# Issuing the radial network's third layer ahead of all four message sums in a graph kernel's TensorE step

## Chip, cores and metric

One core of one Trainium2 chip runs the whole program. The metric is the device time of one execution in microseconds, the median of several.

## What is computed

Two graph layers over 12,500 nodes and 200,000 edges that are sorted by destination, each with a residual and a layer norm. The stage that matters here covers the first layer (graph attention) and, in its shadow, the edge weights of the second:

```python
e = a_src[src] + a_dst[dst]; e = where(e > 0, e, 0.2 * e)
alpha = exp(e - e_max[dst])
msg = h[src] * alpha[:, :, None]
agg = segment_sum(msg, dst)              # per node, with sum(alpha) as divisor
...
h = silu(edge_attr @ fc_w1 * c1)         # radial network, per edge
h = silu(h @ fc_w2 * c2)
w = h @ fc_w3 * c2                       # 256 weights per edge, used by layer two
```

## The kernel before

The program has a setup and four stages one after the other: A (attention over edges, with the radial network), B (nodes), C (second layer over edges), D (nodes). Edges are cut into 1664 tiles of 128. Stage A takes them in 416 groups of 4 tiles (GROUP = 4), and its buffers have 4 slots (TURN = 4). Each engine has a function `step_a(g, s, there)` of its own, which `steps` calls for each g: some steps are written out, the rest run in a loop whose body holds four steps. Engines meet through counting semaphores alone, and each engine takes its instructions in the order in which they are written. A step works on several groups at once, as in a software pipeline.

What one step g of stage A does on each engine, in order:

- **TensorE** (PE, L827 to L878): `sums(0)` and `sums(1)` of group g-2 (L846), `third_layer()` of group g-3 (L836), the load of four block numbers (L854, through a helper), `sums(2)` and `sums(3)` (L846), the second radial layer (L861), the first one (L865), the look-up of the destinations' logits (L870), the transposes of the one-hot matrices (L877). `sums(k)` multiplies the one-hot matrix of tile k with its 260 columns of messages; it is one fp32 matmul, which the trace shows as two weight loads and two passes.
- **VectorE** (DVE, L1135 to L1202): `message(0)`, `message(1)`, `message(2)` (L1143), a reduction of the logits (L1162), a half silu (L1139), L1172, `add_up(0)` (L1151), L1075, `message(3)`, L1182, `add_up(1)`, a half silu for the second layer (L1139, counted by `s_h2`), `add_up(2)`, L1193, `add_up(3)`, and the one-hot matrices of a later group (L1198). `add_up(k)` adds the sums of tile k from PSUM to the node block's row in SBUF.
- **ScalarE** (ACT, L641 to L678): half of the third layer's results out of PSUM (`radial_weights(0)`: L648 twice, L650), the exp of the attention logits (L660, which waits for L1193), the other half (`radial_weights(1)`, counted by `s_wev`), index conversion, two tanh, the copy of the transposes.
- **GpSimd** (POOL, L529 to L536): four indirect DMAs (L534), each of which gathers the rows of one tile four groups after the one whose slot it takes; it waits until the sums of that tile are done (`s_agg`).
- **SyncE** (L389 to L408) issues the stage's other transfers.

`sums(k)` writes one of two PSUM banks, and so waits for the add of the tile two before it; `t` counts tiles, `s_acc` counts finished adds:

```python
t = GROUP * (g - 2) + k
wait(pe, s_msg, t + 1)     # message(k) is in the buffer
wait(pe, s_acc, t - 1)     # add_up of tile t-2 is done: PSUM bank 2 + k % 2 is free
```

`third_layer()` writes banks 4 and 5 and waits for the second layer's half silu of its group (`s_h2`, made a step earlier) and for ScalarE to have emptied both banks (`s_wev`, complete with the last L650 of the step before).

Of the kernel before, what the change touches and what calls it, by code (L numbers as in the profile page):

```python
# [56 lines left out]
def wait(eng, s, value):  # L57

    if not (isinstance(value, int) and value <= 0):
        eng.wait_ge(s, value)  # L60
# [9 lines left out]
def landed(g, slot, dmas=1):  # L70

    return dmas * (16 // TURN * g + 16 - 16 // TURN * slot)
# [16 lines left out]
def bass_gat_equivariant_kernel(nc, x, xT, edges_sd, window_ends, ea8, ea4, W, WT, att_src, att_dst, bias, skip_W,  # L89
# [28 lines left out]
    with ExitStack() as ctx:  # L118
# [208 lines left out]
        def numbers(eng, row, at, n, below):  # L327

            return nc.values_load_multi_w_load_instructions(row[:, ds(at, n)], engines=(eng.engine,), min_val=0,
                                                            max_val=below - 1,  # L330
                                                            skip_runtime_bounds_check_because=IN_RANGE)[1]
# [426 lines left out]
        def _(pe):  # L758
# [68 lines left out]
            def step_a(g, s, there):  # L827
                n, m, p, o = (s + 1) % TURN, (s - 1) % TURN, (s - 2) % TURN, (s - 3) % TURN

                def third_layer():  # L830

                    wait(pe, s_h2, g - 2)
                    wait(pe, s_wev, 6 * (g - 3))
                    for k in range(2):
                        for i in range(2):
                            last = mm(PS[:, 4 + i, k * D:(k + 1) * D],  # L836
                                      h2[i * MUL:(i + 1) * MUL, o % 2, k * P:(k + 1) * P],
                                      fc3[i * MUL:(i + 1) * MUL, :], start=True, stop=True)
                            if k == 1:
                                last.then_inc(s_f3, 1)  # L840

                def sums(k):
                    t = GROUP * (g - 2) + k
                    wait(pe, s_msg, t + 1)
                    wait(pe, s_acc, t - 1)
                    mm(PS[:, 2 + k % 2, 0:HW], oh[:, p, k, :], hg[:, p, k, :], start=True, stop=True).then_inc(s_agg, 1)  # L846

                if there(g - 2):
                    sums(0)
                    sums(1)  # L850
                if there(g - 3):
                    third_layer()
                if there(g):
                    b = numbers(pe, block_row, g * GROUP, GROUP, NB)  # L854
                if there(g - 2):
                    sums(2)
                    sums(3)
                if there(g - 1):
                    wait(pe, s_h1, g)
                    wait(pe, s_h2, g - 1)  # L860
                    mm(PS[:, 7, 0:2 * P], fc2[:, :], h1[:, m % 2, :], start=True, stop=True).then_inc(s_f2, 1)  # L861
                if there(g + 1):
                    wait(pe, s_ea[n], landed(g + 1, n))
                    wait(pe, s_h1, g + 1)
                    mm(PS[:, 6, 0:2 * P], fc1[:, :], eat[0:2 * NBAS, n, :], start=True, stop=True).then_inc(s_f1, 1)  # L865
                if there(g):
                    wait(pe, s_ots, g + 1)
                    wait(pe, s_z, 5 * (g - 1) + 1)
                    for k in range(GROUP):
                        last = mm(PS[:, 1, k * 6 * H:(k + 1) * 6 * H], ots[:, s, k, :],  # L870
                                  ac3[:, ds(b[k], 1), :, :].rearrange("p o i j -> p (o i j)"), start=True, stop=True)
                    last.then_inc(s_ad, 1)
                if there(g + 1):
                    wait(pe, s_oh, g + 2)
                    wait(pe, s_ots, g + 1)
                    for k in range(GROUP):
                        last = nc.tensor.transpose(otp[:, k, :], oh[:, n, k, :].bitcast(BF16)[:, 1::2], ident_b[:, :])  # L877
                    last.then_inc(s_otp, 1)  # L878

            steps(pe, NG, 1, 3, step_a)  # L880


# [530 lines left out]
```

## Time and profile before

| | us |
|---|---|
| median of 3 runs | 6677.67 |
| lowest, highest | 6675.81, 6677.92 |
| the profiled execution's own time | 6677.67 |
| span of its trace | 6676.0 |
| TensorE busy over the span | 6261.7 |
| VectorE busy | 5162.0 |
| GpSimd busy | 4710.9 |
| ScalarE busy | 3701.9 |

The execution's own time is 1.7 us above the span of its trace. Busy times of different engines overlap. Stage A fills the trace from about 180 us to about 2310 us; from 250 us on it repeats one step with one period.

### The profile page before, as it was taken

How to read it: one execution, taken by the hardware profiler on the slowest of the kernel's cores; microseconds unless marked ns; L12 is line 12 of the kernel's file. 1: busy time of each engine (PE TensorE's matmuls, PEld its weight loads, DVE VectorE, ACT ScalarE, POOL GpSimd, SP SyncE). 2: the span in 40 equal slices, each digit the busy share in tenths (PEclk: the TensorE clock that was granted, in tenths of full speed). 3: DMA queues.
4: the chain of work that ended last, by engine and by line, in shares of the span. 5: the costliest groups of instructions: out<-in, count | busy, mean ns of one | idle time of the engine just before them, and what ended most of it. 6: DMA issues, size and time to landing. Idle time of an engine off the chain costs nothing.

```text
span 6676.0 us, 214920 instructions
## 1 busy us (share of the span) xinstructions
PE 6261.7 (94%) x46102; PEld 4544.0 (68%) x46103; DVE 5162.0 (77%) x16784; ACT 3701.9 (55%) x11167; POOL 4710.9 (71%) x4057
## 2 busy tenths in 40 slices
PE   6899999999999888899999999999999999999976
PEld 5555555555555555677777777777777777777754
DVE  3899999999999899766767667676676766767679
ACT  2566666666666545555555555555555555555522
POOL 3777777777777655577777777777777777777778
PEclk9999999999999988999999999999999999999999
DMA  5899899999999844588888888888888888888898
GB/s 186 242 265 262 264 263 262 264 264 263 263 263 263 244 154 157 133 137 137 138 136 137 137 138 138 136 137 137 137 138 136 137 137 137 138 136 137 137 267 297
DMA packets 1213481, 1244.72 MB, mean 186 GB/s; under 512 B 216575, under 2 KB 1124736, under 8 KB 1213344
## 3 DMA queue, kind: packets, MB, share of 16 engines
q0 software_dynamic: 328176, 468.28, 45.3%
q1 hardware_dynamic: 885266, 776.00, 37.8%
q8 instruction: 14, 0.23, 0.0%
q14 instruction: 25, 0.20, 0.0%
HBM read 641.49 MB, written 602.17 MB: 186 GB/s over the span
## 4 chain that ended last, share of the span: by engine, by line
PE 55%; issue 4%; POOL 3%; DVE 2%; DMA 0%; POOLq 0%; ACT 0%; DVEq 0%; SPq 0%; ACTq 0%
PE PS L921 25%; PE PS L939 13%; PE PS L956 8%; PE PS L964 5%; PE PS L968 2%; POOL d_n L591 1%; PE PS L931 1%; POOL arena L554 1%; POOL out L585 0%; POOL arena L550 0%; PE PS L893 0%; DVE arena L1246 0%; PE PS L930 0%; DVE arena L1238 0%; POOL d_n L588 0%
## 5 line engine op out<-in xcount | busy, mean ns | idle before, releaser
L573 POOL DMA_INDIRECT part<-arena,c_idx x1664 | 2582.7, 1552 | 1055.6 <-issue 528.5
L534 POOL DMA_INDIRECT big<-h_tab,big x1664 | 1630.6, 980 | 512.2 <-issue 386.3
L921 PEld LDWEIGHTS PS<-arena 128*128 128x128 f32 x13312 | 1550.0, 192 | 499.3 <-issue 496.9
L921 PE MATMUL PS<-arena 128*128 128x128 f32 x13312 | 1708.5, 282 | 1.9 <-DVE arena L1321 1.9
L718 ACT COPY arena<-PS 128x512 f32<-128x512 f32 x1664 | 978.3, 588 | 675.2 <-PE PS L921 675.2
L846 PE MATMUL PS<-big 128*128 128x260 f32 x3328 | 953.3, 409 | 161.1 <-DVE big L1143 158.3
L1281 DVE TENSOR_TENSOR arena<-PS,srcF 128x512 f32<-128x512 f32 x416 | 287.6, 691 | 926.9 <-PE PS L968 926.9
L939 PE MATMUL PS<-arena,w2m 128*64 128x128 f32 (+1 forms) x6656 | 902.2, 392 | 0.3 <-ACT arena L718 0.2
L648 ACT ACTIVATE big<-PS,arena 128x128 f32<-128x128 f32 x1664 | 513.7, 359 | 660.7 <-PE PS L836 660.7
L1151 DVE TENSOR_TENSOR big<-big,PS 128x260 f32 x1664 | 700.2, 421 | 205.3 <-PE PS L846 155.7
L846 PEld LDWEIGHTS PS<-big 128*128 128x128 f32 x3328 | 565.0, 189 | 419.9 <-issue 289.1
L730 ACT COPY arena<-PS 128x512 f32<-128x512 f32 x832 | 488.3, 587 | 619.6 <-PE PS L964 614.2
L956 PE MATMUL PS<-big,arena 128*128 x4992 | 679.7, 272 | 4.9 <-DMA arena<-src_tab 4.9
L736 ACT COPY arena<-PS 128x512 f32<-128x512 f32 x832 | 488.9, 588 | 249.1 <-PE PS L939 190.7
L1143 DVE TENSOR_TENSOR big<-big 128x256 f32<-128x256 f32 x1664 | 625.7, 417 | 0.0
L1298 DVE TENSOR_TENSOR arena<-PS,arena 128x384 f32<-128x384 f32 x832 | 459.5, 552 | 162.3 <-PE PS L956 161.1
L964 PE MATMUL PS<-ident,arena 128*128 128x128 f32 x3328 | 499.3, 273 | 0.7 <-ACT arena L736 0.7
L836 PE MATMUL PS<-arena 64*128 64x256 f32 x3328 | 472.8, 402 | 0.8 <-ACT big L650 0.8
L1309 DVE TENSOR_TENSOR arena<-arena 128x384 f32<-128x384 f32 x832 | 457.6, 550 | 0.0
L939 PEld LDWEIGHTS PS<-arena,w2m 128*64 128x64 f32 x6656 | 346.2, 136 | 163.5 <-issue 162.8
L1310 DVE TENSOR_TENSOR arena<-PS,arena 128x384 f32<-128x384 f32 x832 | 456.9, 549 | 0.0
L956 PEld LDWEIGHTS PS<-big,arena 128*128 128x128 bf16 x4992 | 423.5, 97 | 46.3 <-issue 5.7
(179 smaller groups left out, 9567.8 us busy)
## 6 DMA issues: line engine op xcount, KB each, us to landing
w_tab<-big SPq DMA_DIRECT2D x416, 520.0 KB
arena<-w_tab SPq DMA_DIRECT2D x1664, 130.0 KB
part<-arena SPq DMA_DIRECT2D x1664, 32.1 KB
ot_tab<-big SPq DMA_DIRECT2D x416, 128.0 KB
arena<-ot_tab SPq DMA_DIRECT2D x416, 128.0 KB
arena<-part SPq DMA_DIRECT2D x392, 128.5 KB, 3.5
big<-h_tab,big POOLq DMA_INDIRECT x1664
part<-arena,c_idx POOLq DMA_INDIRECT x1664
```

The costliest lines, as they stand in the source:

```text
L534: pool.indirect_dma_start(hg[:, s, k, :], None, h_tab, bass.IndirectOffsetOnAxis(ap=sidx[:, s, k:k + 1], axis=0)).then_inc(s_hg[s], 16)
L573: pool.indirect_dma_start(part[q], bass.IndirectOffsetOnAxis(ap=c_idx[:, s, k:k + 1], axis=0), o_cmb[:, s, k, :], None, compute_op=ALU.add ...
L648: a.mul(wst[:, o, k, 0:2 * MUL], PS[:, 4 + i, k % 2 * D:k % 2 * D + 2 * MUL], sh[:, o, k, 0:1]).then_inc(s_wev, 1)
L718: a.copy(midT[:, k, :, :], PS[:, T_BANK[k], :].rearrange("p (c e) -> p c e", c=4)).then_inc(s_cmT, 1)
L736: a.copy(oT_sb[:, :, :], PS[:, OT_BANK, :].rearrange("p (j e) -> p j e", j=4)).then_inc(s_coTsb, 1)
L846: mm(PS[:, 2 + k % 2, 0:HW], oh[:, p, k, :], hg[:, p, k, :], start=True, stop=True).then_inc(s_agg, 1)
L921: last = mm(PS[:, T_BANK[k], j * P:(j + 1) * P], mid[:, m % 2, k, 2 * j:2 * j + 2, :].rearrange("p c u -> p (c u)"), same[:, m, k, :], sta ...
L939: last = mm(PS[k * MUL:(k + 1) * MUL, OT_BANK, first * P:(first + n_comps) * P], w2m[:, min(first, 1), :], midT[:, k, first:first + n_comp ...
L956: last = mm(PS[:, Y_BANK[n % 2], k * D:(k + 1) * D], c_ot[:, n // 2, n % 2 * PAIR + k, :], y3[:, ds(b[k], 1), i, :].rearrange("p o d -> p ...
L964: last = nc.tensor.transpose(PS[:, O_BANK, j * P:(j + 1) * P], oT_sb[:, j, :], ident[:, :])
L1143: v.tensor_tensor(x, x, hg[:, o, k, D:HW].rearrange("p (h o) -> p h o", o=1).to_broadcast([P, H, C]), ALU.mult).then_inc(s_msg, 1)
L1151: v.tensor_tensor(x, x, PS[:, 2 + k % 2, 0:HW], ALU.add).then_inc(s_acc, 1)
```

## The change

One call moves up within the TensorE step: `third_layer()` is issued ahead of `sums(0)` and `sums(1)` and no longer between `sums(1)` and `sums(2)`. Nothing is added or removed, and no other engine's code changes.

```diff
@@ -845,11 +845,11 @@
+                if there(g - 3):
+                    third_layer()
                 if there(g - 2):
                     sums(0)
                     sums(1)
-                if there(g - 3):
-                    third_layer()
                 if there(g):
                     b = numbers(pe, block_row, g * GROUP, GROUP, NB)
                 if there(g - 2):
```

## Rows read from the trace of the kernel before

**Rows 1.** The page's first part: busy us, share of the span, instructions.

```profile
PE 6261.7 (94%) x46102; PEld 4544.0 (68%) x46103; DVE 5162.0 (77%) x16784; ACT 3701.9 (55%) x11167; POOL 4710.9 (71%) x4057
```

**Rows 2.** Windows: busy time of each engine by stretch, granted clock, DMA share, GB/s.

```profile
1000.00:2000.00 1000.00, 927.27 (x5449) 591.88 (x5448) 904.61 (x3115) 605.69 (x2333) 762.49 (x780) 1.00 0.91 263
6420.00:6640.00 220.00, 160.84 (x645) 115.29 (x643) 210.79 (x886) 56.02 (x324) 190.95 (x323) 1.00 1.01 336
```

**Rows 3.** Waits from 1000 to 2000 us: in total, times, longest.

```profile
ACT big L648 <- PE PS L836: 309.6, 195, 1.6
POOL big L534 <- issue: 178.4, 585, 0.3
...
PE PS L846 <- DVE big L1143: 72.7, 194, 0.4
DVE big L1151 <- PE PS L846: 71.8, 195, 0.4
PEld PS L836 <- issue: 66.0, 195, 0.3
```

**Rows 4.** Timeline of TensorE's matmuls, one step: start us, busy us, instructions.

```profile
1199.64 1.14 PE L846 MATMUL PS<-big 128*128 128x260 f32 x4 [0.38 <-DVE big L1143]
1200.71 1.14 PE L836 MATMUL PS<-arena 64*128 64x256 f32 x8
1201.78 1.14 PE L846 MATMUL PS<-big 128*128 128x260 f32 x4
1202.76 0.59 PE L861 MATMUL PS<-arena 128*128 128x256 f32 x2
1203.28 0.69 PE L865 MATMUL PS<-arena 16*128 16x256 f32 x2
1203.91 0.26 PE L870 MATMUL PS<-arena,big 128*128 x4
1204.02 0.38 PE L877 MATMUL PS<-ident_b,big 128*128 128x128 bf16 x4
1204.78 1.14 PE L846 MATMUL PS<-big 128*128 128x260 f32 x4 [0.38 <-DVE big L1143]
```

**Rows 5.** Timeline of VectorE, the same step.

```profile
1199.09 1.09 DVE L1143 TENSOR_TENSOR big<-big 128x256 f32<-128x256 f32 x3
...
1200.67 0.42 DVE L1151 TENSOR_TENSOR big<-big,PS 128x260 f32 x1
...
1201.52 0.42 DVE L1151 TENSOR_TENSOR big<-big,PS 128x260 f32 x1
1201.85 0.41 DVE L1139 SCALAR_TENSOR_TENSOR arena<-arena,PS 128x256 f32<-128x256 f32 x1
1202.64 0.43 DVE L1151 TENSOR_TENSOR big<-big,PS 128x260 f32 x1 [0.37 <-PE PS L846]
1202.98 0.17 DVE L1193 TENSOR_SCALAR big<-big 128x16 f32<-128x16 f32 x1
1203.29 0.42 DVE L1151 TENSOR_TENSOR big<-big,PS 128x260 f32 x1
```

**Rows 6.** Timeline of ScalarE, the same step.

```profile
1203.19 0.22 ACT L660 ACTIVATE big<-big 128x16 f32<-128x16 f32 x1 [0.43 <-DVE big L1193]
...
1203.81 0.37 ACT L650 COPY big<-PS 128x256 f32<-128x256 f32 x1
```

**Rows 7.** Timeline of GpSimd, two of its gathers.

```profile
1202.21 0.94 POOL L534 DMA_INDIRECT big<-h_tab,big  x1 [0.30 <-issue]
1203.46 0.94 POOL L534 DMA_INDIRECT big<-h_tab,big  x1 [0.30 <-issue]
```

**Rows 8.** Timeline of weight loads and adds in stage A's first step with sums.

```profile
180.34 0.42 DVE L1151 TENSOR_TENSOR big<-big,PS 128x260 f32 x1
...
180.88 0.50 PEld L846 LDWEIGHTS PS<-big 128*128 128x128 f32 x2 [1.27 <-issue]
180.91 2.07 PE L846 MATMUL PS<-big 128*128 128x260 f32 x4 [0.57 <-DVE big L1151]
181.19 0.42 DVE L1151 TENSOR_TENSOR big<-big,PS 128x260 f32 x1
...
181.72 0.53 PEld L846 LDWEIGHTS PS<-big 128*128 128x128 f32 x2 [0.34 <-issue]
```

## The prediction

> **What bounds the kernel now.** I read the page's busy times first, to see that TensorE leads over the whole span at 94% [rows 1]. The change touches stage A alone, so the views that decide are of that stage. In the window from 1000 to 2000 us TensorE is busy 927 us, VectorE 905 and GpSimd 762 at the full clock [rows 2]: three engines are near full and none is full. The list of waits over the same 1000 us holds 195 steps, so one step takes 1000 / 195 = 5.13 us; it names two waits of about 0.37 us in each of them that belong together: `sums(0)` on TensorE waits for `message(0)` of VectorE, and an add on VectorE waits for sums of TensorE [rows 3]. The timelines show where. A TensorE step runs from 1199.64 to 1204.78, 5.14 us, and it sits idle only before `sums(0)`, for 0.38 us [rows 4]. VectorE sits idle only before `add_up(2)`, 0.37 us [rows 5]. So the period is a cycle through both engines: `message(0)`, `sums(0)`, `sums(1)`, third layer, `sums(2)`, `add_up(2)`, the rest of VectorE's step, the next `message(0)`. Without their waits TensorE would need 5.14 - 0.38 = 4.76 us and VectorE 4.77.
>
> GpSimd follows closely: its gathers start 1.25 us apart [rows 7], 5.00 us for four. That is the floor of the stage if the other two get faster.
>
> **The change, part by part.** It adds no instruction. It moves the eight passes of `third_layer()`; their two waits move with them.
>
> 1. *What it takes away.* `third_layer()` doesn't need this step's messages, so TensorE can start it while VectorE is at `message(0)`. The idle 0.38 us before `sums(0)` goes, a gain of at most 0.38.
>
> 2. *Whether third_layer's own waits hold it up.* It needs the last L650 of ScalarE's step before, which ends at 1203.81 + 0.37 = 1204.18 [rows 6]; TensorE ends its step at 1204.02 + 0.38 = 1204.40 [rows 4]. Ready in time, by 0.22 us, in the schedule of before; what becomes of that margin is worked out below. Its half silu (`s_h2`) started at 1201.85, far earlier [rows 5].
>
> 3. *What it uncovers.* The third layer stood between `sums(1)` and `sums(2)`, and 1.07 us (1200.71 to 1201.78) of it covered a round trip: `sums(2)` may not write its PSUM bank until `add_up(0)` has emptied it, and `sums(3)` not until `add_up(1)` has. With the four sums in a row both waits lie open. The trace holds this very pattern once, in the first step with sums, where there is no third layer yet: `add_up(0)` runs from 180.34 to 180.76, the next weight load starts at 180.88, 0.12 us after it; `add_up(1)` starts at 181.19 (0.85 after the first), ends at 181.61, and the weight load of `sums(3)` starts at 181.72, 0.11 us after that. TensorE's idle time is put down to L1151 there [rows 8].
>
> The Trainium skill, page "Perfetto Trace Analysis", section "Optimizing Tensor Performance" (Matmuls), says that independent matmul groups should rotate through different PSUM banks so that emptying one overlaps the next group's matmuls. Here two banks serve four sums, and the trace's first step agrees that the matmuls then wait; the page speaks against this order.
>
> **The new cycle**, from the first weight load of `sums(0)`; TensorE is now the engine that is waited for at `add_up(0)`:
>
> - to the start of `add_up(0)`: 0.87, as from the sums at 1201.78 (their weights load 0.01 earlier) to `add_up(2)` at 1202.64, which waits for them too [rows 4, 5].
> - `add_up(0)` to `add_up(1)`: 0.85 (1200.67 to 1201.52, without a wait; between them VectorE does L1075, `message(3)` and L1182) [rows 5]. The first step shows 0.85 as well.
> - `add_up(1)` and the hand-over: 0.42 + 0.11 = 0.53 [rows 8]. `sums(3)` starts at 0.87 + 0.85 + 0.53 = 2.25.
> - `sums(3)` and the second layer, to the start of L865: before, 1201.78 to 1203.28 is 1.50 for four passes and L861. A pass takes (1.07 - 0.19) / 4 = 0.22, where 1.07 is the distance between the starts of two sections and 0.19 my estimate of the one uncovered weight load; two passes fewer give 1.06 [rows 4].
> - L865 to L870: 0.63 [rows 4].
> - L870 to the third layer: no row shows it directly. L877's passes end at 1204.40. At the other seams the next section starts 0.07 before the modelled end of the last (1199.64 + 1.14 = 1200.78, but 1200.71), so 1204.33 - 1203.91 = 0.42. Bounds: 0.11 (the distance at which L877 follows L870) and 0.63 (the largest distance between neighbours of this kind) [rows 4].
> - third layer to `sums(0)`: 1.07 [rows 4].
>
> Sum: 2.25 + 1.06 + 0.63 + 0.42 + 1.07 = 5.43 us, against 5.14: 0.29 us more in each step. Seen as a balance: the 0.38 goes, the order of sections is otherwise the same work, and the sums now take 2.25 us to the start of `sums(3)`.
>
> Ahead of the 64-row third layer the weight loads pause 0.34 us in each step (66.0 / 195) and then wait for nothing that the trace shows [rows 3]: there the next weights are not loaded under the last passes. The page "TensorEngine Tiling (Array Packing)" of the Trainium skill, Key Properties, says that a change of tiling mode drains the array. This trace agrees, and the seam from the 128-row transposes to the third layer is new. Without such a pause there the term would be near its lower bound, the step 5.12 us and the time about the same as before.
>
> *The other cycles, to see that none is longer.* From `sums(0)`: `add_up(2)` follows `add_up(1)` by no more than the 0.33 of the half silu (1201.52 to 1201.85) and as much again, so 1.72 + 0.67 = 2.39. L1193 comes 0.34 later, L660 another 0.21, the last L650 ends 0.99 after L660 starts [rows 5, 6]: 3.93. The next third layer starts at 2.25 + 1.06 + 0.63 + 0.42 = 4.36. ScalarE stays hidden by some 0.4 us; were it late by more, that would be next. VectorE alone needs 4.77 and would wait about 0.6 us before `add_up(0)`. The second layer L861 waits for the half silu that starts 0.33 after `add_up(1)`, that is at 2.05 and ends at 2.46, plus 0.11: 2.57, while `sums(3)` keeps the array until about 2.25 + 0.19 + 0.44 = 2.88: hidden. The gathers need 5.00 and keep 0.4 us of slack. The block numbers' load is run by TensorE's sequencer, which gets to it while the array works on the third layer: hidden. If it weren't, it would delay `sums(2)`, which has slack: it can start at 0.87 + 0.53 = 1.40, its two passes last 0.63, and `sums(3)` waits until 2.25 anyway.
>
> **The total.** 416 groups, less the first few, which wait for their first gathers: 410 steps at 0.29 are 119 us. The profiled execution took 6677.67 itself (span 6676.0), which is also the median of the runs. 6677.7 + 119 = 6797 us, 1.8% slower. The granted clock should stay: in a later stage TensorE is busy 161 of 220 us, 73%, at clock 1.00 [rows 2], and stage A would keep over 80%.
>
> **The rivals.**
>
> *Faster: the third layer fills the wait and nothing new is uncovered.* The period falls until GpSimd's gathers bind, 5.00: -0.13 x 410 = -53, 6624 us. It decides if `sums(3)` can start less than 1.96 us after `sums(0)` (5.14 less the 3.18 of the other terms). For it: both idle times in the lists are of the cycle that the change cuts. Against it: `add_up(0)` to the hand-over behind `add_up(1)` is 1.38 in the trace's own first step, and `sums(0)` must come before that. Chance 0.07.
>
> *No change.* The gain of 0.38 and the new waits cancel within 0.03 us a step; it needs the seam at its lower bound. 6678 us, chance 0.05.
>
> *Slower by more: each new hand-over costs more than the 0.11.* In the steady loop TensorE's sequencer has register instructions for loop counts and thresholds around each wait, which the unrolled first step has not. Bound from above by the idle of 0.38 that a step shows now for its one wait: up to 0.2 more at `sums(3)` and at L861 together, 5.63, +0.49 x 410 = 201, 6879 us. For it: two such waits follow each other. Against it: the loop's `sums(0)` starts 1199.64 - (1199.09 + 0.42) = 0.13 after `message(0)` ends [rows 4, 5]. Chance 0.08.
>
> **How the numbers follow.** The forecast (slower, period 5.33 to 5.56, so 6755 to 6850) has 0.80. The upper end comes from 0.1 more at the hand-overs, the lower from the seam 0.1 shorter. The range that holds 8 in 10 is a little wider, 6735 to 6860, taking in part of the third rival. A measurement of this kernel tells 0.2%, 13 us, from no change; faster 0.07, same 0.05, slower 0.88.
>
> **What would show it.** In the changed kernel's steady steps: TensorE idle before `sums(2)` (about 0.3 us) and before `sums(3)` (about 0.1 to 0.2), both put down to VectorE's L1151, and none before `sums(0)`; VectorE idle before `add_up(0)`, 0.5 to 0.6 us, put down to L846, and none before `add_up(2)` worth naming; 184 steps in 1000 us in place of 195; DMA rate near 263 x 5.14 / 5.43 = 249 GB/s; GpSimd idle longer before one gather in four; stages B to D unchanged. It is wrong if VectorE has no wait at `add_up(0)`, if the third layer waits for ScalarE, or if the seam after the transposes is far from 0.42.

## The result, and the profile after

The changed kernel takes 6798.12 us (median of 4 runs, 6792.06 to 6802.32) against 6677.8 us before (4 runs). The ratio is 1.0177, with a 95% interval from 1.016 to 1.0195: slower by 120 us. The forecast was 6797 us. The profiled execution took 6803.88 us itself.

The busy times of the whole program barely move, as they should when nothing is added; compare [rows 1]. TensorE's rises by 94 us, nearly all of it on the sums: two sums back to back are busy for 1.14 us, two that stand alone for 0.68 each, 0.22 more in each of 416 steps:

```profile
PE 6355.5 (93%) x46102; PEld 4511.6 (66%) x46103; DVE 5151.9 (76%) x16784; ACT 3715.3 (55%) x11167; POOL 4831.6 (71%) x4057
```

In the window from 1000 to 2000 us all compute engines but GpSimd are less busy than in [rows 2], at the same granted clock, and the transfers slow down from 263 to 249 GB/s:

```profile
1000.00:2000.00 1000.00, 916.10 (x5154) 543.75 (x5153) 852.32 (x2946) 579.87 (x2210) 775.56 (x737) 1.00 0.89 249
```

The list of waits over the same stretch has 184 steps in place of 195 [rows 3], so a step takes 5.43 us. Each step now has two waits of TensorE for L1151, and two of VectorE for L846:

```profile
ACT big L660 <- DVE big L1193: 354.2, 184, 1.9
...
DVE big L1151 <- PE PS L846: 147.9, 369, 0.6
POOL big L534 <- issue: 114.6, 376, 0.3
POOL big L534 <- PE PS L846: 110.0, 361, 0.3
...
PE PS L846 <- DVE big L1151: 83.9, 368, 0.3
```

TensorE's timeline of one step, against [rows 4]:

```profile
1202.97 1.14 PE L846 MATMUL PS<-big 128*128 128x260 f32 x4
1204.41 0.68 PE L846 MATMUL PS<-big 128*128 128x260 f32 x2 [0.29 <-DVE big L1151]
1205.25 0.68 PE L846 MATMUL PS<-big 128*128 128x260 f32 x2 [0.17 <-DVE big L1151]
1205.76 0.59 PE L861 MATMUL PS<-arena 128*128 128x256 f32 x2
1206.29 0.69 PE L865 MATMUL PS<-arena 16*128 16x256 f32 x2
1206.91 0.26 PE L870 MATMUL PS<-arena,big 128*128 x4
1207.03 0.38 PE L877 MATMUL PS<-ident_b,big 128*128 128x128 bf16 x4
1207.34 1.14 PE L836 MATMUL PS<-arena 64*128 64x256 f32 x8
1208.41 1.15 PE L846 MATMUL PS<-big 128*128 128x260 f32 x4
```

The wait ahead of `sums(0)` is gone, as the change was to bring about. In its place stand 0.29 us ahead of `sums(2)` and 0.17 ahead of `sums(3)`. The x4 at 1202.97 are the passes of `sums(0)` and `sums(1)` in one row. Three rows of the weight loads of the same step, `sums(3)` first:

```profile
1205.22 0.30 PEld L846 LDWEIGHTS PS<-big 128*128 128x128 f32 x2 [0.55 <-DVE big L1143]
...
1207.01 0.23 PEld L877 LDWEIGHTS PS<-ident_b,big 128*128 128x128 bf16 x4
1207.34 0.73 PEld L836 LDWEIGHTS PS<-arena 64*128 64x128 f32 x8
```

VectorE's side, against [rows 5]:

```profile
1203.84 0.42 DVE L1151 TENSOR_TENSOR big<-big,PS 128x260 f32 x1 [0.57 <-PE PS L846]
...
1204.60 0.17 DVE L1182 TENSOR_TENSOR big<-big 128x16 f32<-128x16 f32 x1
1204.69 0.42 DVE L1151 TENSOR_TENSOR big<-big,PS 128x260 f32 x1
1205.02 0.41 DVE L1139 SCALAR_TENSOR_TENSOR arena<-arena,PS 128x256 f32<-128x256 f32 x1
1205.35 0.42 DVE L1151 TENSOR_TENSOR big<-big,PS 128x260 f32 x1
1205.69 0.17 DVE L1193 TENSOR_SCALAR big<-big 128x16 f32<-128x16 f32 x1
1206.08 0.42 DVE L1151 TENSOR_TENSOR big<-big,PS 128x260 f32 x1 [0.23 <-PE PS L846]
```

Read together they are the cycle: `sums(0)` 1202.97, `add_up(0)` 1203.84 (0.87), `add_up(1)` 1204.69 (0.85), weights of `sums(3)` 1205.22 (0.53), L865 1206.29 (1.07), L870 1206.91 (0.62), third layer 1207.34 (0.43), `sums(0)` 1208.41 (1.07): 5.44 us. (The row names L1143 for the weights of `sums(3)`, that is `message(3)`, which ended at 1204.69; `add_up(1)` ended at 1205.11, 0.11 before them.)

GpSimd, against [rows 7]: three of four gathers take 0.95 us as before, one takes 1.37, and the idle time ahead of each stays 0.30. Three of them:

```profile
1204.05 0.94 POOL L534 DMA_INDIRECT big<-h_tab,big  x1 [0.30 <-PE PS L846]
1205.30 0.95 POOL L534 DMA_INDIRECT big<-h_tab,big  x1 [0.30 <-PE PS L846]
1206.55 1.37 POOL L534 DMA_INDIRECT big<-h_tab,big  x1 [0.30 <-issue]
```

### The profile page after: what moved, and what is told of

It is laid out like the page before. It is cut to its first block, busy times and chain, and to the rows that moved or that the text cites. A ratio compares the mean times of both kernels' runs of the same rounds, so it can differ in the third digit from the quotient of the medians.

```text
span 6802.2 us, 215021 instructions
## 1 busy us (share of the span) xinstructions
PE 6355.5 (93%) x46102; PEld 4511.6 (66%) x46103; DVE 5151.9 (76%) x16784; ACT 3715.3 (55%) x11167; POOL 4831.6 (71%) x4057
## 4 chain that ended last, share of the span: by engine, by line
PE 54%; issue 5%; POOL 3%; DVE 1%; POOLq 0%; DMA 0%; SPq 0%; ACT 0%; DVEq 0%; ACTq 0%
PE PS L921 24%; PE PS L939 12%; PE PS L956 8%; PE PS L964 5%; PE PS L968 2%; POOL d_n L591 1%; POOL arena L554 1%; PE PS L931 1%; POOL arena L550 1%; POOL out L585 0%; PE PS L930 0%; PE PS L893 0%; DVE arena L1246 0%; POOL d_n L588 0%; DVE arena L1238 0%
## 5 line engine op out<-in xcount | busy, mean ns | idle before, releaser
L534 POOL DMA_INDIRECT big<-h_tab,big x1664 | 1751.5, 1053 | 512.1 <-issue 266.1
L846 PE MATMUL PS<-big 128*128 128x260 f32 x3328 | 1040.6, 415 | 195.3 <-DVE big L1151 192.0
L846 PEld LDWEIGHTS PS<-big 128*128 128x128 f32 x3328 | 530.1, 188 | 673.4 <-issue 418.4
L1151 DVE TENSOR_TENSOR big<-big,PS 128x260 f32 x1664 | 701.0, 421 | 334.6 <-PE PS L846 333.4
L1143 DVE TENSOR_TENSOR big<-big 128x256 f32<-128x256 f32 x1664 | 626.8, 418 | 0.0
L660 ACT ACTIVATE big<-big 128x16 f32<-128x16 f32 x416 | 89.7, 216 | 808.2 <-DVE big L1193 808.2
```

The costliest lines, as they stand in the source:

```text
L534: pool.indirect_dma_start(hg[:, s, k, :], None, h_tab, bass.IndirectOffsetOnAxis(ap=sidx[:, s, k:k + 1], axis=0)).then_inc(s_hg[s], 16)
L1143: v.tensor_tensor(x, x, hg[:, o, k, D:HW].rearrange("p (h o) -> p h o", o=1).to_broadcast([P, H, C]), ALU.mult).then_inc(s_msg, 1)
L1151: v.tensor_tensor(x, x, PS[:, 2 + k % 2, 0:HW], ALU.add).then_inc(s_acc, 1)
```

## The experiments

The question for them was not whether the step grew, which the timelines show, but whether the two waits for the adds are the cause, or the third layer's new seams on TensorE, ScalarE, or the cost of hand-overs. And, if the waits are the cause, what is late next. Every time below stands beside runs of the kernel before on the same chip (medians from 6678.41 to 6682.33 us). Where a step is given to 0.01 us, it is the mean distance of L1162's instructions over 300 steps of the trace, or the distance of two rows shown.

### 1. One message ahead of the adds

```diff
                 if there(g - 2):
+                    message(3)
                     add_up(0)
 ...
-                if there(g - 2):
-                    message(3)
```

> The changed kernel with one more move, on VectorE: message(3) is computed right ahead of add_up(0) and no longer between add_up(0) and add_up(1). Theory (the open bank waits set the step: sums(3) must wait for add_up(1)): add_up(1) can follow add_up(0) by 0.65 us (as add_up(3) follows add_up(2) in the kernel before) in place of 0.85, so the step shrinks by 0.20 from 5.43 to 5.23 us, 410 steps, about 82 us: 6716 us. TensorE still waits for L1151 before sums(2) and less before sums(3). Rival (the third layer's new place costs by its seam on TensorE or by ScalarE, not by the adds): nothing moves, 6798 us.

Measured: 6797.17 us, ratio 1.0176 (1.0162 to 1.019), the changed kernel's own time; the step is 5.43. Taken alone this speaks for the rival. The trace says why it doesn't:

```profile
1204.07 0.42 DVE L1143 TENSOR_TENSOR big<-big 128x256 f32<-128x256 f32 x1
1204.72 0.43 DVE L1151 TENSOR_TENSOR big<-big,PS 128x260 f32 x1 [0.24 <-PE PS L846]
1205.07 0.17 DVE L1075 SCALAR_TENSOR_TENSOR big<-big 128x16 f32<-128x16 f32 x1
1205.27 0.17 DVE L1181 TENSOR_TENSOR big<-big 128x16 f32<-128x16 f32 x1
1205.55 0.43 DVE L1151 TENSOR_TENSOR big<-big,PS 128x260 f32 x1
```

The message had gone, but `add_up(1)` came 0.83 us after `add_up(0)` and not 0.65: L1181 (L1182 in the kernel before) starts only 0.20 after L1075, whose result it needs, and the add 0.28 after that. The add doesn't need L1181's result. But it is preceded by a register instruction of VectorE's sequencer (the node block's number is a dynamic offset), and the profile's view of L1151 puts that at 1205.4, 0.1 us ahead of the add, while in the changed kernel it runs at 1204.6, under `message(3)`. So the message had covered both, the dependence and the sequencer's work; the distance stayed when it left. The experiment thus hardly changed the quantity that it was to change, and the next one does.

### 2. All three instructions ahead of the adds

```diff
-                if there(g - 2):
-                    add_up(0)
                 if there(g - 1):
 ...
                     leaky(zb[:, m % 2, :, :], za[:, m % 2, :, :]).then_inc(s_z, 1)
 ...
                 if there(g - 2):
+                    add_up(0)
                     add_up(1)
```

> The changed kernel with L1075, message(3) and L1182 all ahead of add_up(0) on VectorE, so that add_up(1) follows add_up(0) directly. In the run with message(3) alone moved, add_up(1) still came 0.83 us after add_up(0), because it was queued behind L1075 and L1182, which follow one another by result. Theory: now the distance is 0.65, as between add_up(2) and add_up(3); sums(3) starts at 2.05, the step takes 5.23 us, 6678 + 0.09 x 410 = 6715 us. Rival (the distance of the adds doesn't set the step): 6798 us.

Measured: 6722.96 us, ratio 1.0066 (1.0052 to 1.008); the step is 5.24.

```profile
1203.23 0.43 DVE L1151 TENSOR_TENSOR big<-big,PS 128x260 f32 x1
1203.88 0.43 DVE L1151 TENSOR_TENSOR big<-big,PS 128x260 f32 x1 [0.22 <-DVE big L1151]
```

```profile
1202.36 0.74 PEld L846 LDWEIGHTS PS<-big 128*128 128x128 f32 x4 [0.33 <-issue]
...
1204.42 0.30 PEld L846 LDWEIGHTS PS<-big 128*128 128x128 f32 x2 [0.35 <-issue]
```

The distance is 0.65, the weights of `sums(3)` load 2.06 us after those of `sums(0)`, and 0.19 us a step came back: 75 of the 120 us, by moving nothing but where VectorE does three instructions. The distance between the first two adds sets the step. TensorE's order, and so its seams, are those of the changed kernel here.

### 3. A third bank for the sums

```diff
-                    wait(pe, s_acc, t - 1)
-                    mm(PS[:, 2 + k % 2, 0:HW], oh[:, p, k, :], ...
+                    wait(pe, s_acc, (t, t - 1, t - 2, t - 2)[k])
+                    if k == 2 and there(g - 1):
+                        wait(pe, s_z, 5 * (g - 1) + 1)
+                    mm(SUM_BANK[k], oh[:, p, k, :], ...
 ...
                     wait(pe, s_z, 5 * (g - 1) + 1)
+                    wait(pe, s_acc, GROUP * (g - 2) + 3)
```

> The changed kernel with a third PSUM bank for the sums: sums(2) writes free columns of bank 1, sums(3) the bank of sums(0). sums(2) then waits for no add of its own group and sums(3) for add_up(0) alone (the look-up in bank 1 waits for add_up(2), sums(2) for the reduction L1162). Theory (the banks' waits are what costs): sums(3) starts at 0.87 + 0.42 + 0.11 = 1.40 after sums(0) in place of 2.25. What is late next is the second radial layer, which waits for the half silu behind add_up(1): 0.87 + 0.85 + 0.33 + 0.41 + 0.12 = 2.58; then 0.64 to L865, 0.62, 0.43 and 1.07: 5.34 us a step, 6678 + 0.20 x 410 = 6760 us. Rival (tiling seams, not banks): 6798 us.

Measured: 6759.93 us, ratio 1.0118 (1.0103 to 1.0134), against 6760 expected, and a step of 5.34.

```profile
1203.47 1.17 PEld L850 LDWEIGHTS PS<-big 128*128 128x128 f32 x6 [0.33 <-DVE big L1148]
1205.23 0.30 PEld L850 LDWEIGHTS PS<-big 128*128 128x128 f32 x2 [0.59 <-DVE big L1148]
1206.05 0.30 PEld L865 LDWEIGHTS PS<-arena 128*128 128x128 f32 x2 [0.52 <-issue]
```

(The four sums use bank 2, bank 3, the columns from 128 on of bank 1, and bank 2 again. L850 is `sums`, L1148 `message`, L865 the second layer in this kernel.) Besides the lines shown, `add_up(k)` reads the same banks. Three sums now load in a row. The time came out as worked out, though one step of the working was wrong: `sums(3)` starts at 1.76 and not at 1.40, because it also needs `message(3)`, which VectorE does after `add_up(0)`. It did no harm, because the second layer cannot start before 2.58, as worked out, and hides it. The rule of the Trainium skill that independent matmul groups should rotate through different PSUM banks (page "Perfetto Trace Analysis", Matmuls) holds here as far as this: the third bank gave back 38 us, and the next wait kept the rest.

### 4. and 5. The second layer last, with three banks and with two

```diff
-                if there(g - 1):
-                    wait(pe, s_h1, g)
-                    wait(pe, s_h2, g - 1)
-                    mm(PS[:, 7, 0:2 * P], fc2[:, :], ...
 ...
                     last.then_inc(s_otp, 1)
+                if there(g - 1):
+                    wait(pe, s_h1, g)
+                    wait(pe, s_h2, g - 1)
+                    mm(PS[:, 7, 0:2 * P], fc2[:, :], ...
```

> As the three banks, and the second radial layer L861 goes to the end of the TensorE step, where its half silu is long done. Theory: no wait of the sums or of L861 is in the cycle any more; ScalarE's last L650 before the third layer is: add_up(2) at 2.39, L650 ends at 3.93, 0.05 to 0.12, third layer 1.07: 5.05 to 5.12 us, 6640 to 6670 us, at least as fast as the kernel before with the third layer first. Rival (seams): with the third layer first the step stays at 5.4, 6790 us.

> Pair to the run before: the same order of sections on TensorE, but the sums keep their two banks. Theory: sums(3) must wait for add_up(1) again, 2.25 after sums(0), and the rest is the same work: about 5.42 us a step, 6793 us. The difference between this run and its pair, some 125 us or more, is then the price of two banks alone. Rival (the order and its seams cost, not the banks): both runs the same.

Measured: three banks 6853.49 us, ratio 1.026 (1.0246 to 1.0274), step 5.57; two banks 6820.02, ratio 1.0211 (1.0197 to 1.0225), step 5.49. The order is the reverse of what was expected, so as a test of the banks the pair failed. The weight loads of the run with three banks:

```profile
1200.89 1.17 PEld L850 LDWEIGHTS PS<-big 128*128 128x128 f32 x6 [0.33 <-issue]
1202.65 0.30 PEld L850 LDWEIGHTS PS<-big 128*128 128x128 f32 x2 [0.59 <-DVE big L1148]
1203.29 0.29 PEld L865 LDWEIGHTS PS<-arena 16*128 16x128 f32 x2 [0.34 <-issue]
1203.94 0.51 PEld L871 LDWEIGHTS PS<-arena,big 128*128 128x128 bf16 x4 [0.36 <-issue]
1204.55 0.24 PEld L878 LDWEIGHTS PS<-ident_b,big 128*128 128x128 bf16 x4
```

`sums(3)` is at 1.76 after `sums(0)` (1200.89) again, for `message(3)`: the third bank did bring it forward by 0.49 us against the two banks' 2.25. What took that back is the look-up L871: its four weight loads take 0.51 us and the transposes follow 0.61 us after it starts, where [rows 4] have 0.11. The look-up shares bank 1 with `sums(2)` in this kernel and waits for `add_up(2)`, which ends at 1203.69. Each of its four parts has a register instruction of TensorE's sequencer ahead of it, and the view of L871 puts these from 1203.8 to 1204.2, each 0.1 us ahead of its weight load. In the changed kernel they run from 1206.0 to 1206.4, under the first layer, and the four loads follow as one block from 1206.9. So the array waits there for the sequencer, which itself had waited for the add. No run moved this wait alone; the run with two banks, which has the same order of sections and not this wait, shows 0.11 from the look-up to the transposes. In that run the rest of TensorE's step, from `sums(3)` on, takes 3.24 us, 0.07 more than expected for L861's new place.

### 6. Another cover for the round trip

```diff
                     sums(0)
                     sums(1)
+                if there(g + 1):
+                    wait(pe, s_ea[n], landed(g + 1, n))
+                    wait(pe, s_h1, g + 1)
+                    mm(PS[:, 6, 0:2 * P], fc1[:, :], ...
```

The same block is removed from its old place.

> The changed kernel with the first radial layer (L865, 0.62 us) moved in between sums(1) and sums(2), as a new cover for the round trip. Theory: sums(2) starts at 1.07 + 0.62 = 1.69 after sums(0) and never waits, sums(3) still at 2.25. TensorE's own cycle would then be 4.7 us, and the next thing that is late is ScalarE: add_up(2) at 1.69 + 0.87 = 2.56, last L650 1.54 later plus 0.12, then third layer 1.07: 5.29 us a step, 6739 us, and TensorE waits for L650 before the third layer. Rival 1 (ScalarE is not late): the gathers bind at 5.01 us, 6625 us. Rival 2 (the bank round trip is not the cause, the seams are): as many seams as in the changed kernel, 6798 us.

Measured: 6709.57 us, ratio 1.0046 (1.0032 to 1.0059); the step is 5.21.

```profile
1200.54 0.74 PEld L846 LDWEIGHTS PS<-big 128*128 128x128 f32 x4 [0.33 <-issue]
1201.62 0.29 PEld L856 LDWEIGHTS PS<-arena 16*128 16x128 f32 x2 [0.34 <-issue]
1202.24 0.30 PEld L846 LDWEIGHTS PS<-big 128*128 128x128 f32 x2 [0.33 <-issue]
1202.79 0.30 PEld L846 LDWEIGHTS PS<-big 128*128 128x128 f32 x2 [0.25 <-issue]
...
1204.69 0.73 PEld L836 LDWEIGHTS PS<-arena 64*128 64x128 f32 x8 [0.45 <-ACT big L650]
```

```profile
1204.27 0.37 ACT L650 COPY big<-PS 128x256 f32<-128x256 f32 x1
```

`sums(2)` starts at 1.70 and no longer waits for the add, `sums(3)` at 2.25 as before; and as expected TensorE now waits for L650 ahead of the third layer. Of the 0.08 us that the step was expected too long, 0.07 is the hand-over behind L650: 0.05 us (1204.64 to 1204.69) and not 0.12. 89 us of the 120 came back, where 59 were expected, with the third layer still first: the third layer's place is not slow in itself, the uncovered round trip is.

### 7. and 8. The exp out of the way, and its control

The first run has the edit of experiment 6 and this one, the control this one alone:

```diff
+                if there(g - 3):
+                    radial_weights(1)
                 if there(g - 1):
                     wait(act, s_z, 5 * g)
                     a.activation(hg[:, m, :, D:HW], za[:, m % 2, :, :], ACT.Exp).then_inc(s_p, 1)
-                if there(g - 3):
-                    radial_weights(1)
```

> As the run with the first layer as cover, and on ScalarE the exp of the logits (L660) comes after radial_weights(1) and no longer ahead of it, so that the third layer's banks are emptied without waiting for VectorE's L1193. Theory: ScalarE's chain leaves the cycle, TensorE needs about 4.7 us, VectorE 4.77, and GpSimd's gathers bind with 4 x 1.25 = 5.01 us a step: -0.13 x 410 = -53, 6625 us, faster than both kernels; waits for gathers show on VectorE. Rival (the exp comes too late for the next message(0), or hand-overs add up): 5.2 us or more, 6700 us.

> Control: the kernel before, with only the move of the exp behind radial_weights(1). Theory: its cycle goes through message(0), sums and add_up(2) and not through ScalarE, so nothing changes: 6678 us within 0.2%. Rival (the exp's place alone is worth something, and the change of order on TensorE is not needed for it): 6625 us.

Measured: 6679.15 us, ratio 0.9998 (0.9989 to 1.0007), with the cover; 6681.17 us, ratio 1.0004 (0.9995 to 1.0013), for the kernel before with the move alone. The control did nothing, as expected. The other run won back the whole loss, with the third layer first, but not the 53 us more that the gathers' 5.01 us had promised: its mean step is 5.17, and its steps vary (90% of them between 4.88 and 5.60). VectorE waits for gathers to land in 39 of its 193 steps from 1000 to 2000 us, and the kernel before in none of its own there:

```profile
DVE big L1172 <- DMA big<-h_tab,big: 14.8, 39, 1.5
```

### 9. and 10. Less traffic in the steps

```diff
+            with sp.Fori(0, NG) as g:
+                for k in range(GROUP):
+                    sp.dma_start(part[k][...], zeros[:, :]).then_inc(s_zero, 16)
+            sp.wait_ge(s_zero, 16 * GROUP * NG)
             steps(sp, NG, 3, 3, step_a)
```

These transfers are taken out of `step_a` and issued ahead of it.

> The run with the first layer as cover and the exp late gave 6679 us and not the 6625 that the gathers' 5.01 us would allow; its steps vary and VectorE waits for gathers that land late. Here its 1664 zeroing stores are issued ahead of stage A and not in it, which lengthens the start by some 150 to 250 us (so that the total says nothing) and takes a tenth of the traffic out of the steps. Read: the step in the window from 1000 to 2000 us. Theory (DMA traffic of 262 GB/s is a floor of the stage near 5.1 us): the step falls to GpSimd's 5.01 to 5.05 us. Rival (waits among the engines hold it): it stays at 5.15 us.

> Control: the kernel before with the same stores ahead of stage A. Theory: its step is set by the cycle of message(0), sums and add_up(2), with no wait for a transfer, so it stays at 5.14 us in the window from 1000 to 2000 us. Rival (the traffic sets the step of the kernel before as well): it falls below 5.10.

Measured, by the windows from 1500 to 2500 us, since stage A starts later in both than the expectations took it to (the totals are 7568 and 7553 us): first the run with cover and late exp, then the kernel before. The last number of the POOL column counts gathers, four to a step.

```profile
1500.00:2500.00 1000.00, 951.57 (x5403) 599.43 (x5403) 919.33 (x3086) 616.29 (x2315) 765.11 (x772) 1.00 0.84 235
```

```profile
1500.00:2500.00 1000.00, 927.14 (x5448) 591.97 (x5449) 901.78 (x3116) 605.90 (x2334) 762.92 (x779) 1.00 0.85 237
```

193 steps of 5.18 us, and 195 of 5.13: with 235 GB/s in place of 262, and 237 in place of 263, neither got faster. Each was run once; at this size, a tenth less, the traffic is not the floor.

### 11. and 12. Three gathers for four

```diff
-                    for k in range(GROUP):
+                    for k in range(GROUP - 1):
                         wait_apart(pool, s_agg, GROUP * (g - TURN) + k + 1)
 ...
-                    wait(dve, s_hg[m], landed(g - 1, m, GROUP))
+                    wait(dve, s_hg[m], landed(g - 1, m, GROUP - 1))
```

> The run with the first layer as cover and the exp late, leaving out the gather of the fourth tile of each group (its buffer keeps old values, so a quarter of the messages are of wrong rows). That run took 6679 us: in many of its steps VectorE's L1172 started late, behind the landing of gathers, and with a tenth of the traffic taken out the step stayed at 5.17 us. Theory (the gathers' delivery is the floor, not their traffic): with three gathers in place of four the floor falls to about 3.9 us, and the step goes to what VectorE and TensorE need, 4.8 us: 6678 - 0.34 x 410 = 6540 us. Rival (waits among TensorE, VectorE and ScalarE hold the step): it stays near 5.15 us, 6680 us.

> The kernel before, leaving out the same gathers. Theory: its step is the cycle of message(0), sums, third layer and add_up(2), so it stays at 5.14 us and 6678 us. Rival (the kernel before stood at the floor of the gathers): the step falls below 5.08 us, under 6655 us.

Measured: 6622.13 us, ratio 0.9909 (0.9892 to 0.9925), with the cover and the exp late: 57 us less than the same kernel with all gathers, a step of 5.02. The kernel before: 6682.05 us, ratio 1.0003 (0.9994 to 1.0013). So the gathers did hold the one kernel in part and not the other. The run takes away both a quarter of GpSimd's issuing and a quarter of what is delivered, so it doesn't tell the two apart. And the step did not come down to 4.8: `sums(2)` starts 2.01 us after `sums(0)` in the step at 1202 us, and not 1.70. The rows of that step, of VectorE, of TensorE's sequencer (L329 is the helper that loads the block numbers) and of the weight loads:

```profile
1202.76 0.41 DVE L1139 SCALAR_TENSOR_TENSOR arena<-arena,PS 128x256 f32<-128x256 f32 x1
```

```profile
L329 PEldq TENSOR_LOAD <-rows x1: 474/474/474, 1203.4 to 1203.4; - x1
```

```profile
1202.13 0.74 PEld L846 LDWEIGHTS PS<-big 128*128 128x128 f32 x4 [0.37 <-issue]
1203.28 0.29 PEld L856 LDWEIGHTS PS<-arena 16*128 16x128 f32 x2 [0.42 <-issue]
1204.14 0.30 PEld L846 LDWEIGHTS PS<-big 128*128 128x128 f32 x2 [0.56 <-DVE big L1143]
```

The first layer L856, the new cover, waits for a half silu of VectorE, which ends at 1203.17. TensorE's sequencer gets to the load of the block numbers only behind that wait; the load takes 0.47 us, to 1203.91, and `sums(2)` follows 0.23 later. `add_up(0)` was done at 1203.59 and `message(2)`, which the row names, at 1202.67. From 1000 to 2000 us, 0.23 is also the median from the end of that load to `sums(2)`, which starts 1.90 us after `sums(0)` on average (1.88 in the run of experiment 7, 1.70 in that of experiment 6). In the changed kernel the same load runs at 1202.5, ahead of `sums(0)` at 1202.97, and is hidden, as the prediction took it to be. How much of the 5.02 us this accounts for no run shows.

## Why the prediction was right, and what it missed

- *The gain at the front.* `sums(0)` no longer waits for `message(0)`: the 0.38 us are gone from the list of waits.
- *What the third layer had covered.* Right, and shown in three ways: the waits moved to L846 behind L1151; shortening the distance of the adds by 0.20 us shortened the step by 0.19, with TensorE's order untouched (experiment 2); a third bank and another cover each gave part of the loss back, the bank 38 us as worked out, the cover 89 where 59 were expected (experiments 3 and 6). The pair of experiments 4 and 5 had been meant to price the banks by the totals, and failed at that.
- *The terms of the cycle.* Worked out: 0.87, 0.85, 0.53, 1.06, 0.63, 0.42, 1.07, together 5.43. Measured: 0.87, 0.85, 0.53, 1.07, 0.62, 0.43, 1.07, together 5.44. The row of the trace's first step with sums [rows 8] carried the term that mattered most, the 1.38 us from one add's start to the weights behind the next.
- *The seam after the transposes.* No row had it; 0.42 was an estimate with bounds of 0.11 and 0.63, and 0.43 came out. The reason that went with it was oversized. The prediction said that without a pause there the term would be near 0.11 and the step 5.12. But the weight loads of L877 start 0.10 behind those of L870 and take 0.23 themselves, and the pause behind them is 0.10 (1207.24 to 1207.34), so without it the step would be 5.33 at the least. The drain at a change of tiling mode that the Trainium skill names ("TensorEngine Tiling (Array Packing)", Key Properties) is in line with a pause at this seam, of 0.10 us.
- *ScalarE stays hidden by 0.4 us.* The last L650 ends at 1206.88, 0.46 ahead of the third layer. Experiment 6 shows that it really is what comes next.
- *The total.* 410 steps at 0.29 to 0.30 us are 119 to 123 us; 120 were measured.

Two things were missed. The prediction expected GpSimd to stand idle longer ahead of one gather in four. Its idle time stayed 0.30 us ahead of each, and one gather's own record grew from 1.08 to 1.37 us. It also did not name the wait of 0.23 us ahead of `add_up(3)`, which follows from `sums(3)` coming late and costs nothing while TensorE sets the step.

And one number of a rival was not borne out: the floor of 5.00 us that it gave the gathers came from the distances of those alone that start without a wait. In the one run that took both the adds and ScalarE out of the cycle the step stopped at 5.17; gathers that had not landed were part of what held it (experiments 7 and 11), and the late load of the block numbers stood in its steps too. No run with all gathers came near the rival's 6624 us.

## What to carry to other kernels

Before moving work up to fill a wait, ask what it covers where it stands: here 1.07 us of matmuls lay between two users of the same two PSUM banks, and the round trip behind them (sum, add, and back, 1.40 us) cost more when it lay open than the 0.38 us of idle time that went: 0.38 + 0.29 = 0.67 us in each step. The first step of a pipeline, where one partner is still missing, can show the uncovered pattern once, with its price, as it did here. And work through the cycle after the change to the second and third thing that would be late; the order with the third layer first became as good as the old one only when two more things were moved, the first layer as a new cover and the exp behind ScalarE's copies, and better than the old one in no run with all gathers. Last, look at what stands behind each wait in an engine's own instruction stream: register work that is free while the engine is busy is not free once a late wait stands ahead of it (experiments 1, 4 and 11).

## What the runs showed of the hardware

- A gather's record on GpSimd can grow with the step: the gap ahead of each was 0.30 us both before and after the change, while the duration of one in four went from 1.08 us to 1.37, by as much as the step grew, against 0.95 for the others. The busy share of such an engine says little; the distance of the starts says what it does. What happens inside the longer record wasn't found. The gap is not always constant: with three gathers a step in the kernel before (experiment 12) GpSimd waited 335 us in 201 waits from 1000 to 2000 us.
- Register instructions behind a late wait can cost more than the wait. The four look-ups took 0.61 us in place of 0.11 where they stood behind a wait for an add (experiment 4), and 0.46 (1203.55 to 1204.01) where a wait for a half silu stood a little way ahead of them (experiment 6). The load of four block numbers, 0.33 to 0.47 us on TensorE's sequencer, was hidden in the changed kernel and held `sums(2)` in experiment 11. On VectorE an add came 0.28 us behind a short instruction that it doesn't need, where it comes 0.09 behind it when other work covers its register instruction (experiment 1).
- Hand-overs between engines: a weight load started 0.11 us after the end of the VectorE add that it waited for, and in the step shown of experiment 6 one started 0.05 us after the end of the ScalarE copy that it waited for.
